# Holding back SyncE's later weight transfers until the first operands have landed, and fewer warm-up products in the first attention

**Profiler page.** One profiled execution on the slowest core, in us unless ns is written; L12 is line 12 of the kernel. 1 busy time (PEld: TensorE's weight loads), 2 busy tenths in 40 slices (PEclk: granted clock), 3 DMA queues, 4 the chain that ended last, 5 costly groups with the idle time before them and its releaser, 6 DMA issues.

```text
span 247.9 us, 5259 instructions; the slowest of 8 cores (246.3 to 247.9 us)
## 1 busy us (share of the span) xinstructions
PE 229.9 (93%) x1454; PEld 174.9 (71%) x1462; DVE 161.6 (65%) x543; ACT 160.1 (65%) x521; POOL 91.3 (37%) x111
## 2 busy tenths in 40 slices
PE   8999999999989898998989899898989987999996
PEld 3588656868478665886568684686747854959995
DVE  2054399855997379954999459983699643435342
ACT  2287279856987568964989559885689763742210
POOL 4044089202973058600883019800387000000000
PEclk9999999999999999999999999999999999799999
DMA  6999999999160002400051000600000000000000
GB/s 119 250 276 296 328 352 326 336 330 314 78 256 3 1 1 67 189 1 4 0 189 64 4 1 0 254 3 0 3 3 1 0 4 1 0 3 0 3 0 11
DMA packets 5998, 25.23 MB, mean 102 GB/s; under 512 B 828, under 2 KB 2172, under 8 KB 5330
## 3 DMA queue, kind: packets, MB, share of 16 engines
q1 hardware_dynamic: 5458, 24.29, 30.4%
q10 hardware_dynamic: 512, 0.61, 0.9%
HBM read 24.83 MB, written 0.07 MB: 100 GB/s over the span
## 4 chain that ended last, share of the span: by engine, by line
PE 50%; issue 27%; DVE 8%; POOL 7%; ACT 6%; DVEq 0%; POOLq 0%; ACTq 0%
PE ps L819 6%; PE ps L673 5%; PE ps L614 5%; PE ps L715 5%; PE ps L561 4%; POOL rnorm L1043 4%; PE ps L791 3%; PE ps L829 3%; PE ps L638 3%; PE ps L752 2%; PE ps L801 2%; PE ps L690 2%; DVE turned L1157 2%; PE ps L805 2%; ACT squares L900 1%
## 5 line engine op out<-in xcount | busy, mean ns | idle before, releaser
L1043 POOL TENSOR_TENSOR rnorm<-sumsq,minus_half 128x4 f32<-128x4 f32 x48 | 50.9, 1067 | 33.0 <-DVE sumsq L1149 33.0
L942 ACT ACTIVATE probs<-ps,row_min 128x128 f32<-128x128 f32 (+1 forms) x128 | 37.3, 351 | 2.5 <-DVE row_min L1191 1.6
L1027 POOL TENSOR_TENSOR rstd<-moments,minus_half 128x1 f32<-128x1 f32 x10 | 5.5, 555 | 79.2 <-DVE moments L1236 51.0
L1191 DVE TENSOR_REDUCE row_min<-ps 128x2 f32<-128x256 f32 (+1 forms) x64 | 24.7, 388 | 13.7 <-PE ps L673 11.2
L673 PE MATMUL ps<-keys_t,queries_t 128*128 128x256 f32 x96 | 30.3, 397 | 0.0
L561 PE MATMUL ps<-warm 128*128 128x512 bf16 x93 | 27.4, 406 | 1.6 <-DVE warm L1330 1.2
L1031 POOL TENSOR_TENSOR rot_cos<-rot_cos,rot_sin 128x256 f32<-128x256 f32 x36 | 26.2, 728 | 5.5 <-DVE rot_sin L1142 3.8
L715 PE MATMUL ps<-values,probs_t 128*128 128x65 f32 x192 | 26.9, 269 | 0.0
L715 PEld LDWEIGHTS ps<-values,probs_t 128*128 128x128 f32 x192 | 24.8, 191 | 2.4 <-issue 1.2
L947 ACT ACTIVATE probs_t<-ps 128x256 f32<-128x256 f32 (+1 forms) x58 | 22.1, 381 | 6.0 <-PE ps L690 5.5
L638 PE MATMUL ps<-const,turned 128*128 128x128 f32 x96 | 19.9, 288 | 6.3 <-DVE turned L1157 4.6
(11 more groups left out here) (154 smaller groups left out, 440.3 us busy)
## 6 DMA issues: line engine op xcount, KB each, us to landing
wqkv<-in_wqkv SPq DMA_DIRECT2D x5, 1536.0 KB, 27.0
wqkv<-in_experts SPq DMA_DIRECT2D x8, 768.0 KB, 5.0
wo_w<-in_wo_w SPq DMA_DIRECT2D x6, 853.0 KB, 18.5
wqkv<-in_wqkv SPq DMA_DIRECT2D x2, 512.0 KB, 13.8
w_full<-in_w_full SPq DMA_DIRECT2D x6, 128.0 KB, 25.1
row<-in_row SPq DMA_DIRECT2D x1, 578.0 KB, 11.1
wkv_a<-in_wkv_a SPq DMA_DIRECT2D x2, 256.0 KB, 5.0
wqo_a<-in_wqo_a ACTq DMA_DIRECT2D x2, 256.0 KB, 8.3
```

The costliest lines, as they stand in the source:

```text
L942: act.activation(probs[:, n % DEEP, h, 0:keys], found, ACT.Exp, bias=row_min[:, n % DEEP, h:h + 1], scale=-1.0).then_inc(p_sb, 1)
L1043: pool.tensor_tensor(rnorm[:, m % DEEP], sumsq[:, m % DEEP], minus_half[:], ALU.pow).then_inc(rn_sb, 1)
L1191: dve.tensor_reduce(row_min[:, n % DEEP], found, AX.X, ALU.min).then_inc(mn_sb, 1)
```

**Starting point.**

| what | value |
|---|---|
| time, median of 3 runs | 249.63 us (249.46 to 249.89) |
| the profiled execution's own time | 249.7 us |
| span of its slowest core (core 2) | 247.9 us, cores 246.3 to 247.9 us |
| PE busy | 229.9 us, 93% of the span |
| DVE, ACT, POOL busy | 161.6, 160.1, 91.3 us |
| DMA | 25.23 MB, nearly all engines busy in the first 60 us |
| chain that ended last, by engine | PE 50%, issue 27%, DVE 8%, POOL 7%, ACT 6% |

**Reference program.**

```python
def _L0_xattn_ref(q, kv, Wq, Wk, Wv, Wo, bo):     # 16 heads of 64, INNER = 1024
    qh = (q @ Wq).reshape(B, N, 16, 64).transpose(0, 2, 1, 3)
    kh = (kv @ Wk).reshape(B, M, 16, 64).transpose(0, 2, 1, 3)
    vh = (kv @ Wv).reshape(B, M, 16, 64).transpose(0, 2, 1, 3)
    attn = softmax(einsum('bhnd,bhmd->bhnm', qh, kh) * 64 ** -0.5)
    out = einsum('bhnm,bhmd->bhnd', attn, vh)
    return out.transpose(0, 2, 1, 3).reshape(B, N, 1024) @ Wo + bo
...
x = x + tanh(g_xattn[0]) * _L0_xattn_ref(_layernorm(x), ctx_512, ...)   # here
x = x + tanh(g_ffn[0]) * _L0_ffn_ref(_layernorm(x), ...)                # 6 layers
x = x + tanh(g_xattn[1]) * _L1_xattn_ref(_layernorm(x), ctx_512, ctx_512, ...)
x = x + tanh(g_ffn[1]) * _L1_ffn_ref(_layernorm(x), ...)                # experts
```

**Patch.** After the value weights, SyncE waits until both transfers of `loaded["ctx"]` have landed, and only then issues the output weights and all that stands behind them. In the first attention the warm-up products go from 8 to 2 ahead of `project_keys`, from 5 to 1 ahead of the first `project`, and from 2 to 0 ahead of the first `project_values`. The nine at the very start stay, as does all else.

```diff
@@ -52,7 +52,7 @@
-WARM = {"start": 9, "keys": 8, "queries": 5, "values": 2, "drain": 2, "residual": 2, "norm": 3, "gelu": 2, "second_norm": 11,
+WARM = {"start": 9, "keys": 2, "queries": 1, "values": 0, "drain": 2, "residual": 2, "norm": 3, "gelu": 2, "second_norm": 11,
         "second_queries": 1, "expert_norm": 9, "expert_tokens": 2}
@@ -499,6 +499,7 @@
             load(resid[:], t["x"], loaded["x"])
             load(wkv_a[:, 0:INNER], t["wkv_a"][:, 0:INNER], loaded["ctx"])
             load(wkv_a[:, INNER:2 * INNER], t["wkv_a"][:, INNER:2 * INNER], loaded["wv_a"])
+            landed(sp, "ctx")
             load(wqo_a[:, 1, :], t["wqo_a"][:, INNER:2 * INNER], loaded["wo_a"])
             load(row[:], t["row"].partition_broadcast(P), loaded["row"])
             load(const[:, P:], t["const"][:, P:], loaded["const"])
```

**Effect.** Run time went up by 1.4%.

The changed kernel is slower: 253.13 and 253.35 us against 249.64 us before, a ratio of 1.0144 with a 95% interval of 1.0119 to 1.0168.

What follows compares the result with a forecast made beforehand. The prediction took the chain on TensorE as the bound: up to 2.8 us of warm-up saved, 0.5 us back as a wait, 2.3 us remaining. With operands somewhat sooner it took 2.4 us off: 249.6 - 2.4 = 247.2 us, range 246.6 to 248.8.

Steps and rivals of the forecast that it cites:

- The products left out lie on the path and their time is saved: First 12 us: TensorE alone carries the chain, so cutting six, four and two warm-up products saves up to 2.8 us.
- the bound: Most the cut warm-up products could save at their profiled durations: 1.41 + 0.95 + 0.43 = 2.8 us.
- The wait for the context costs only itself, 0.5 us: Ahead of the keys: TensorE ready at 5.9 us, context landed at about 6.4 us, so 0.5 us comes back as wait.
- the strongest way to the other side: First attention: thinner work and the context wait drop TensorE's clock, some 4 us more, about 251.2 us; chance of slower 0.07.
- The core on the page stands for all: Ahead of the keys: one landing time for the context, issued at 1.18 us, landed at about 6.4 us, was used.
- SyncE's pause brings the first operands sooner: First microseconds: output weights and later transfers stop competing, so context and query weights land somewhat sooner; no size given.
- What SyncE holds back has slack: Transfers behind the pause land about 1 us later; constants, row and first layer weights had more slack than that.

**Why the prediction was wrong.**

The cause of the slowdown is TensorE's clock on some of the cores. With two warm-up products ahead of the keys, six of eight cores stood idle until the context had landed, and on the four that waited 0.6 to 1.2 us the clock fell from 2.4 to 1.2 GHz for about 10 us, in the densest part of the first attention: some 5 us of work lost for some 3 us saved. They ended at 249.3 to 250.8 us, where every core had been at or under 247.9 us. That it was the idle time was shown by adding it alone to the kernel before, with all transfers and products in place: all eight cores dropped, and the kernel took 254.1 and 257.4 us on a chip on which the kernel before took 249.1 to 252.7 us.

- *The products left out lie on the path and their time is saved.* Right. Cores without any drop ended at 243.8 and 244.8 us, 3.4 and 3.0 us under before, where 2.4 us were forecast and 2.8 us were the bound. The bound was too low for them because it took the products left out at 0.21 to 0.24 us each, the means on one core; on the first of these two cores the eight products ahead of the keys had taken 2.63 us and not 1.88, partly at half speed, and the keys came 2.1 us sooner although TensorE waited 0.5 us for the context.
- *The wait for the context costs only itself, 0.5 us.* This is the step that failed. The wait was foreseen, and its size was nearly right for the core it was read from (0.64 us), but it was priced as lost time only, when it also decided about the clock. The drop stood in the prediction, as the strongest way to the other side and at 4 us; it measured 5.1 us on core 1. It was given 7 chances in 100 where it was the common case.
- *The core on the page stands for all.* The forecast took one core's landing time, 6.4 us. The context took 4.8 to 6.3 us from issue to landing over the eight cores before and 4.4 to 6.0 us after. The time is the slowest of eight cores, so a change that makes seven cores faster and one slower can lose: with only the eight products ahead of the keys put back, seven cores ended at 244.6 to 245.8 us, and the one that waited 1.1 us for the query weights set the time with 249.2 us.
- *SyncE's pause brings the first operands sooner.* Half right. The query weights took 5.4 to 7.2 us instead of 7.8 to 10.4, the context only about 0.3 us less. A likely reason is that the key, value and query weights, with which the context competes, are issued ahead of the pause in both kernels; that was not tried. The pause alone, with all products kept, showed no gain: 249.8 and 252.1 us, where the kernel before took 249.1 to 252.7 us on the same chip.
- *What SyncE holds back has slack.* Right. The output weights landed at 9.8 to 14.3 us (median 11.8) instead of 10.8 to 13.2 us (median 11.0), about the 1 us that was forecast, and TensorE waited for none of what was held back; with the pause alone it waited for no transfer at all.

Counted over the 48 cores of the six profiled executions without the added idle time (the kernel before, the changed kernel, and its four variants with the pause or the cuts alone, or with part of the products put back): of 27 cores on which TensorE waited for no transfer in the first 24 us none dropped; of two that waited 0.2 or 0.3 us none; of two that waited 0.5 us one; of 17 that waited 0.6 us or more 15. Both exceptions (1.1 and 1.3 us) waited for the query weights with five warm-up products just ahead and two behind. So the products that were cut did work: they covered waits. That products around a wait also protect the clock is not shown. Both exceptions would fit it, but with the idle time added to the kernel before, a wait of 1.0 us just behind eight such products led to a drop all the same. Nor is it shown that they shorten a drop: 3.4 and 6.8 us with all seven products behind the keys kept and only six ahead of them cut, 10.2 us in the changed kernel, but 13.7 us on one core with the idle time added and every product kept.

The Trainium skill (TensorE: Matmul & The Clock Gate, section "What's actually happening") says that half clock is the default and that activity releases it; by that rule dummy products are what holds the clock through a wait, and the traces agree, 0 drops on 27 cores without a wait. Its section "HAM oscillation — how this bites in real kernels" tells of waits for DMA that throw a kernel back to half clock, in an example with waits of 3 to 5 us. Here a wait of 0.64 us was enough (core 2 of the changed kernel), and the measurement decides.

What stays open is the second drop, behind a wait of 0.78 us for ScalarE in the second cross-attention. In the changed kernel it lasted from about 208 to 225 us on core 7, which cost it about 7 us against core 0 and set the 251.3 us. The kernel before has the same wait on all eight cores and the drop on two of them, of 3.5 us, in its profiled execution, and in a few executions on other chips one core stood at 253 us with a mean clock of 0.966, the mark of the long one. Whether the change makes the long one more frequent was not tried. It does not decide the sign: core 6 of the changed kernel had no drop there at all and still stood at 250.1 us, 2.2 us over the slowest core of before.

**What to carry to other kernels.**

Before cutting warm-up products, find what they cover: take the landing times of the operands behind them on all cores, not on one, and leave enough products for the latest. Price a new wait of TensorE twice, once as the wait and once as the drop that it may set off; here 0.6 to 1.2 us of idle time cost 5 us more. When a kernel on several cores gets slower though the chain on the page got shorter, list span and clock of every core first: here the two groups of cores were a clock, not a longer chain.

**What the hardware showed that I had not expected.**

- The drop can come late. On core 1 of the changed kernel TensorE worked again from 6.72 us at full clock, and by the shares it fell only at about 8.5 us; with the keys' products cut alone it fell on core 0 right when the work began again, at 7.5 us. With the idle time added to the kernel before, the longest such lag was 2.4 us (work again at 9.30 us, half clock from about 11.7 us). The slow products can stand that far behind the gap that set them off.
- Waits of 0.5 us led to a drop of 3.4 us on one core and to none on another, and waits of 1 to 2.5 us at one place to drops of 3.4 to 13.7 us. The Trainium skill (TensorE: Matmul & The Clock Gate, section "What's actually happening") states that the monitor's period runs free and does not start with the kernel. That would fit; no run here shows it.
- A drop can be missing from the records: one core had a granted clock of 1.00 while sixteen key products took 3.69 us instead of 2.0, and ended 4 us behind its neighbours. The same holds for the start: on the core profiled before the change the first nine warm-up products take 0.45 us each, half speed, under a recorded clock of 1.00.
